# A four-layer convolution kernel: the last layer's filters generated in 128x32 tiles and rearranged through memory, and the gate of layer 2 folded into its 1x1 filter

## The edit

In `fuse1` the sums over `sc` are split between VectorE (map 0) and ScalarE (map 1). The gate is multiplied into the 1x1 filter by one 128x128 matmul against a diagonal matrix for each `b2`; the filter is then accumulated in the same PSUM tile as the mixture, with one addition to x by VectorE instead of two and no gating by ScalarE. The matmuls of a chunk are 128x64 tiles that write the two halves of the partitions, there are four PSUM tiles in turn instead of two, and the loops are unrolled. In `dynamic3` the generation is split in 6 groups of four 128x32 tiles, each of which writes its own 32 partitions; a copy from PSUM covers 128 partitions as before, with 6 copies instead of 24. The result then goes to a new DRAM tensor in four DMAs, and once all of them have landed comes back in four DMAs that spread it over the partitions.

```diff
@@ -1628,30 +1628,26 @@
     sc, xn, x, st = k["sc"], k["xn"], k["x"], k["small"]
     S = {n: signal(k, "fuse_" + n) for n in
-         ("v", "pe", "act", "steps", "mix_ps", "mixed", "gated", "added", "gsteps")}
+         ("v", "pe", "act", "steps", "pooled", "mix_ps", "mixed", "diag", "scaled_ps", "scaled", "gsteps")}
     pool4, gm = st[:, 0:4], st[:, 4:6]
     h8, lg, wts = st[0:8, 8:12], st[0:4, 12:14], st[0:4, 16:18]
...
     g1, g2, gate = st[0:32, 20:24], st[0:32, 24:28], st[:, 28:32]
     mixw = k["mixw"]
-    gx = [k["arena"][:, CH * i:CH * i + CH] for i in range(2)]
-    p_mix = [ps[:, 512 * (1 + i):512 * (1 + i) + CH] for i in range(2)]
-    p_red = [ps[:, 512 * (6 + i):512 * (6 + i) + CH] for i in range(2)]
-
-    def turns(eng):
-
-        for b2 in range(2):
-            with eng.Fori(0, CPI // 2) as i:
-                for par in range(2):
-                    yield b2, i * 2 + par, i * 2 + (par + b2 * CPI + 1), par
+    diag = [k["arena"][:, 128 * i:128 * i + 128] for i in range(2)]
+    crg = [k["arena"][:, 128 * (2 + i):128 * (2 + i) + 128] for i in range(2)]
+    spare = k["arena"][:, 512:512 + PIX]
+    p_crg = [ps[:, 512 * i:512 * i + 128] for i in range(2)]
+    p_mix = [ps[:, 512 * (2 + i):512 * (2 + i) + CH] for i in range(4)]
 
     with nc.Block() as block:
...
             step = Chain(v, S["steps"])
             v.memset(k["mixw_flat"], 0.0)
-            step(v.tensor_reduce(pool4, sc.rearrange("p h (b n) -> p (h b) n", b=2), AX.X, ALU.add))
+            step(v.tensor_reduce(pool4[:, 0:2], sc[:, 0, :].rearrange("p (b n) -> p b n", b=2), AX.X, ALU.add))
             step(v.tensor_tensor(gm, k["stats"][:, 0:2], k["stats"][:, 10:12], ALU.mult))
+            v.wait_ge(S["pooled"], 2)
             v.tensor_scalar(pool4, pool4, 1.0 / PIX, None, ALU.mult).then_inc(S["v"], 1)
 
...
@@ -1671,17 +1667,21 @@
                                        None, ALU.mult)
             last.then_inc(S["v"], 1)
-            v.wait_ge(S["act"], 5)
-            v.sem_inc(S["added"], 2)
-            for b2, r, n, par in turns(v):
-                v.wait_ge(S["mix_ps"], n)
-                xs = x[:, bass.ds(r * CH + b2 * PIX, CH)]
-                v.tensor_tensor(xs, xs, p_mix[par], ALU.add).then_inc(S["added"], 1)
-                v.wait_ge(S["added"], n + 2)
-                v.wait_ge(S["gated"], n)
-                v.tensor_tensor(xs, xs, gx[par], ALU.add).then_inc(S["mixed"], 1)
-                v.wait_ge(S["mixed"], n + 2)
-                v.bn_stats(k["bn_parts"][:, b2, bass.ds(r, 1), :].rearrange("p a e -> p (a e)"), xs)
+            for b2 in range(2):
+                v.wait_ge(S["gsteps"], 4)
+                v.tensor_scalar(diag[b2], k["ident"][:, :], st[:, 36 + b2:37 + b2], None, ALU.mult).then_inc(S["diag"], 1)
+            for b2 in range(2):
+                v.wait_ge(S["scaled_ps"], b2 + 1)
+                v.tensor_copy(crg[b2], p_crg[b2]).then_inc(S["scaled"], 1)
+            v.wait_ge(S["gsteps"], 5)
+            for n in range(2 * CPI):
+                b2, r = divmod(n, CPI)
+                v.wait_ge(S["mix_ps"], n + 1)
+                xs = x[:, CH * n:CH * n + CH]
+                v.scalar_tensor_tensor(xs, p_mix[n % 4], st[:, 38 + b2:39 + b2], xs, ALU.add, ALU.add)\
+                    .then_inc(S["mixed"], 1)
+                v.wait_ge(S["mixed"], n + 1)
+                v.bn_stats(k["bn_parts"][:, b2, r, :], xs)
 
         @block.tensor
...
@@ -1699,19 +1699,31 @@
             pe.wait_ge(S["act"], 4)
             pe.matmul(ps[:, 3584:3588], k["gp3T"][:, :], g2, start=True, stop=True).then_inc(S["pe"], 1)
+            for b2 in range(2):
+                pe.wait_ge(S["diag"], b2 + 1)
+                pe.matmul(p_crg[b2], k["crW"][:, :], diag[b2], start=True, stop=True).then_inc(S["scaled_ps"], 1)
             pe.wait_ge(S["v"], 4)
-            pe.wait_ge(S["act"], 5)
-            pe.sem_inc(S["mixed"], 2)
-            for b2, r, n, par in turns(pe):
-                pe.wait_ge(S["mixed"], n)
+            for n in range(2 * CPI):
+                b2, r = divmod(n, CPI)
+                pe.wait_ge(S["scaled"], b2 + 1)
+                if n >= 4:
+                    pe.wait_ge(S["mixed"], n - 3)
                 for h in range(2):
-                    pe.matmul(p_mix[par], mixw[:, 2 * h + b2, :], sc[:, h, bass.ds(r * CH + b2 * PIX, CH)],
-                              start=(h == 0), stop=(h == 1))
-                pe.matmul(p_red[par], k["crT"][:, :], xn[:, bass.ds(r * CH + b2 * PIX, CH)],
-                          start=True, stop=True).then_inc(S["mix_ps"], 1)
+                    own = slice(64 * h, 64 * h + 64)
+                    pe.matmul(p_mix[n % 4][own, :], mixw[:, 2 * h + b2, own], sc[:, h, CH * n:CH * n + CH],
+                              start=True, stop=False, skip_group_check=True)
+                for h in range(2):
+                    own = slice(64 * h, 64 * h + 64)
+                    mm = pe.matmul(p_mix[n % 4][own, :], crg[b2][:, own], xn[:, CH * n:CH * n + CH],
+                                   start=False, stop=True, skip_group_check=True)
+                mm.then_inc(S["mix_ps"], 1)
 
         @block.scalar
         def _(act):
+            for b2 in range(2):
+                act.activation(spare, sc[:, 1, PIX * b2:PIX * b2 + PIX], ACT.Identity, accum_out=pool4[:, 2 + b2:3 + b2])\
+                    .then_inc(S["pooled"], 1)
+                act.wait_ge(S["pooled"], b2 + 1)
             act.wait_ge(S["pe"], 1)
             act.activation(g1[:, 0:2], ps[0:32, 1024:1026], ACT.Relu, bias=k["gpb1"][:, 0:1])
...
@@ -1735,12 +1747,6 @@
             act.activation(st[:, 38:40], st[:, 36:38], ACT.Copy,
                            scale=k["vec"][:, VC["cr_b"]:VC["cr_b"] + 1]).then_inc(S["gsteps"], 1)
-            act.wait_ge(S["gsteps"], 5)
-            for b2, r, n, par in turns(act):
-                act.wait_ge(S["mix_ps"], n)
-                act.wait_ge(S["mixed"], n)
-                act.activation(gx[par], p_red[par], ACT.Identity, scale=st[:, 36 + b2:37 + b2],
-                               bias=st[:, 38 + b2:39 + b2]).then_inc(S["gated"], 1)
 
 
...
@@ -2175,26 +2181,26 @@
 def dynamic3(nc, k):
 
+
     ps, x, xp, d = k["psum"], k["x"], k["xp"], k["dram"]
     A = k["arena"]
     QC = C // 4
     w2, b2t = weights3(k)
-    n_w = QC * TAPS * C
+    n_w = QC * TAPS * C // 4
     at = COLS + TAPS * C
     gen = A[:, at:at + n_w]
...
     at += 2 * TAPS * C
     hb = A[:, at:at + NB]
-    hbd = A[:, at + NB:at + NB + 128]
+    hbd = A[:, at + NB:at + NB + 32]
     gm = k["small"][:, 4:6]
     N_G = n_w // CH
     S = {n: signal(k, "dyn_" + n) for n in
-         ("steps", "pooled", "h_ps", "hbd", "gen_ps", "gen_act", "gen_v", "moved0", "moved1", "wb",
+         ("steps", "pooled", "h_ps", "hbd", "gen_ps", "gen_act", "gen_v", "kept", "moved0", "moved1", "wb",
           "conv_ps", "added", "stored")}
     p_g = [ps[:, 512 * i:512 * i + CH] for i in range(4)]
     p_c = [[ps[:, 512 * (4 + 2 * par + h):512 * (4 + 2 * par + h) + CH] for h in range(2)] for par in range(2)]
-    w3 = [w.rearrange("p (g n) -> p g n", n=CH) for w in w2]
     g3 = gen.rearrange("p (g n) -> p g n", n=CH)
 
...
@@ -2203,19 +2209,25 @@
     def chunk(b2, i, c):
         return slice((2 * i + c) * CH + b2 * PIX, (2 * i + c) * CH + b2 * PIX + CH)
+
+    def part(g, j):
+        at = n_w * (j % 2) + CH * g
+        return w2[j // 2][:, at:at + CH]
 
     with nc.Block() as block:
...
             sp.wait_ge(S["gen_act"], N_G // 2)
             sp.wait_ge(S["gen_v"], N_G // 2)
+            for j in range(4):
+                sp.dma_start(k["gen3"][:, j, :], gen[32 * j:32 * j + 4 * NB, :]).then_inc(S["kept"], 16)
+            sp.wait_ge(S["kept"], 16 * 4)
             for b2 in range(2):
                 for h in range(2):
-                    for q in range(4):
-                        b = 2 * h + b2
-                        sp.dma_start(wb[64 * h + QC * q:64 * h + QC * q + QC, b2, :, :],
-                                     gen[32 * q + b:32 * q + b + 1, :]
-                                     .rearrange("a (c t o) -> a c t o", c=QC, t=TAPS)).then_inc(S[f"moved{b2}"], 16)
+                    b = 2 * h + b2
+                    sp.dma_start(wb[64 * h:64 * h + 64, b2, :, :].rearrange("p t o -> p (t o)"),
+                                 k["gen3"][4 * b:4 * b + 4, :, :].rearrange("q j (c n) -> (q j c) n", n=TAPS * C))\
+                        .then_inc(S[f"moved{b2}"], 16)
             for b2, i, n in pairs:
                 for e, (h, c) in enumerate(four):
...
@@ -2235,7 +2247,10 @@
                 if g >= 4:
                     pe.wait_ge(S[("gen_act", "gen_v")[g % 2]], g // 2 - 1)
-                pe.matmul(p_g[g % 4], hbd, w3[g // (2 * CPI)][:, g % (2 * CPI), :], start=True, stop=True).then_inc(S["gen_ps"], 1)
+                for j in range(4):
+                    mm = pe.matmul(p_g[g % 4][32 * j:32 * j + 32, :], hbd, part(g, j), start=True, stop=True,
```

(17 more changed lines are left out.)

## The program it belongs to

```python
# L1: two deformable convolutions s0, s1 of x, mixed per image, plus a gated 1x1 convolution
s0 = deform_conv(x, conv3x3(x, off_w0, off_b0), dw0, db0)
s1 = deform_conv(x, conv3x3(x, off_w1, off_b1), dw1, db1)
cat_pool = jnp.concatenate([s0, s1], axis=1).mean(axis=(2, 3), keepdims=True)
h = jax.nn.relu(conv1x1(cat_pool, wg_w1, wg_b1))
wts = jax.nn.softmax(conv1x1(h, wg_w2, wg_b2), axis=1)
fused = wts[:, 0:1] * s0 + wts[:, 1:2] * s1
g = x.mean(axis=(2, 3), keepdims=True)
...
g = jax.nn.sigmoid(conv1x1(g, gp_w3, gp_b3))
x_reduced = conv1x1(x, cr_w, cr_b)
return fused + x_reduced * g

# L3: a 3x3 convolution whose 64x64x3x3 filters are generated for each image
pooled = jnp.mean(x, axis=(2, 3))
h = jax.nn.relu(pooled @ W1.T + b1)                # 32 hidden values for each image
w = (h @ W2.T + b2).reshape(B, O, C, K, K)
return jax.vmap(conv_one)(x, w)

# the whole
x = x + L0(gn(x)); x = x + L1(gn(x)); x = x + L2(gn(x)); x = x + L3(gn(x))
```

## Where the time went without the edit

| | before |
|---|---|
| median of 3 runs | 1517.17 us (1516.56 to 1517.31) |
| profiled execution, its own time | 1518.79 us |
| its span | 1517.0 us |
| mean granted TensorE clock | 0.91 |
| busy: PE / DVE / ACT / POOL | 1226.1 (81%) / 1058.5 (70%) / 637.0 (42%) / 418.1 us (28%) |
| first instruction of `fuse1` to the first after it | 890.08 to 935.58 us |
| first instruction of `dynamic3` to the end of the span | 1445.86 to 1517.0 us |
| DMA `out_x<-x_sb`, 96 KB, issue to landing | 2.2 us |
| DMA `arena_sb<-pixel_major`, 120 KB, issue to landing | 2.3 us |
| DMA `arena_sb<-arena_sb`, 36 KB, issue to landing | 3.7 us |

### Its profile

How to read it: one execution, slowest core, us unless ns; L and a number is a source line. 1 busy time by engine, 2 the same in 40 slices (tenths; PEclk the granted TensorE clock), 3 DMA queues, 4 the chain that set the end, 5 groups by cost and what they waited for, 6 DMA issues and landing times. The chain is left out here.

```text
span 1517.0 us, 32058 instructions
## 1 busy us (share of the span) xinstructions
PE 1226.1 (81%) x13604; PEld 605.8 (40%) x13604; DVE 1058.5 (70%) x1310; ACT 637.0 (42%) x1003; POOL 418.1 (28%) x272
## 2 busy tenths in 40 slices
PE   3860089959499999999999958879999999999558
PEld 1430077734134444444444434423333333334233
DVE  2679935568678888888888856864666767676623
ACT  1534035345345555555555524514444444445410
POOL 2001011222100000000000001118888888888400
PEclk9985599979589999999999978779999999999779
DMA  4100000002100000000000000400000000000132
GB/s 81 17 1 0 0 3 3 2 27 58 40 14 28 27 28 27 28 27 28 26 18 25 28 2 0 125 1 1 1 1 2 1 2 2 2 1 2 50 37 64
DMA packets 29071, 31.50 MB, mean 21 GB/s; under 512 B 19340, under 2 KB 21837, under 8 KB 28157
## 3 DMA queue, kind: packets, MB, share of 16 engines
q1 hardware_dynamic: 28925, 29.41, 7.8%
HBM read 21.07 MB, written 5.35 MB: 17 GB/s over the span
## 5 line engine op out<-in xcount | busy, mean ns | idle before, releaser
L2072 POOL TENSOR_TENSOR arena_sb<-arena_sb 128x768 f32<-128x768 f32 x168 | 323.0, 1923 | 121.6 <-ACT arena_sb L2033 101.1
L2087 DVE TENSOR_REDUCE arena_sb<-ps 128x4 f32<-128x1536 f32 x108 | 188.6, 1758 | 129.4 <-PE ps L1929 128.1
L2033 ACT ACTIVATE arena_sb<-ps 128x768 f32<-128x768 f32 x216 | 174.8, 810 | 243.1 <-PE ps L1962 241.0
L1476 PE MATMUL ps<-xp_sb,arena_sb 32*120 32x384 f32 x1728 | 207.0, 549 | 25.0 <-DVE arena_sb L1583 21.9
L1588 DVE TENSOR_TENSOR arena_sb<-ps,arena_sb 120x768 f32<-120x768 f32 x216 | 206.8, 957 | 8.2 <-DVE arena_sb L1583 0.8
L1962 PE MATMUL ps<-arena_sb 33*64 33x384 f32 x1728 | 187.5, 502 | 11.3 <-ACT arena_sb L2033 5.4
L1494 PE MATMUL ps<-arena_sb 120*64 120x216 f32 x1536 | 182.3, 359 | 0.0
L1974 PE MATMUL ps<-arena_sb 64*64 64x384 f32 x1728 | 168.0, 488 | 3.4 <-ACT arena_sb L2040 3.4
L1546 ACT ACTIVATE arena_sb<-ps 120x384 f32<-120x384 f32 x216 | 105.9, 490 | 148.7 <-PE ps L1476 148.7
L1583 DVE COPY arena_sb<-ps 120x384 f32<-120x384 f32 x216 | 120.4, 558 | 43.6 <-PE ps L1476 40.7
L1765 POOL MEMSET arena_sb<- 128x64 f32 x1 | 0.2, 151 | 544.8 <-POOLq L210 544.8
(11 more groups left out here) (228 smaller groups left out, 1478.0 us busy)
## 6 DMA issues: line engine op xcount, KB each, us to landing
arena_sb<-pixel_major SPq DMA_DIRECT2D x96, 120.0 KB, 2.3
pixel_major<-arena_sb SPq DMA_DIRECT2D x24, 108.0 KB
x_sb<-in_x SPq DMA_DIRECT2D x4, 576.0 KB, 9.1
arena_sb<-arena_sb SPq DMA_DIRECT2D x8, 288.0 KB, 6.0
xn_sb<-in_W SPq DMA_DIRECT2D x1, 2304.0 KB, 8.1
arena_sb<-in_W SPq DMA_DIRECT2D x1, 2304.0 KB, 8.2
out_x<-x_sb SPq DMA_DIRECT2D x24, 96.0 KB, 2.2
arena_sb<-arena_sb SPq DMA_DIRECT2D x16, 36.0 KB, 3.7
```

What stands on the lines that cost most here:

```text
L1476: mm = pe.matmul(out, k["spr"][32 * row:32 * row + 32, q, :], hat[32 * row:32 * row + 32, slot, :], start=True, stop=True)
L2033: act.activation(pt[g % SLOTS].rearrange("p (h n) -> p h n", h=2), p_scores(g), ACT.Exp)\
L2072: pool.tensor_tensor(acc, first, pt[g % SLOTS], ALU.add).then_inc(S["pool_added"], 1)
L2087: v.tensor_reduce(part.rearrange("p (a u j) -> p a u j", a=3, u=NB)[:, a, :, jc], p_m(m), AX.X, ALU.max)\
```

## Timing with the edit

Run time went down by 1.4%.

The kernel takes 1496.51 us (median of 4 runs, 1494.35 to 1497.53) against 1517.24 us before: a ratio of 0.986, 95% interval 0.9843 to 0.9877, or 20.7 us less. The forecast was 1495.2 us. The profiled execution after took 1497.53 us.

A forecast was written before the change was run, and what follows sets the result against it. TensorE was taken to bound layer 2's loop, and both stretches to stand alone between barriers. Layer 2's minus 12.5 and layer 4's minus 10.4 sum to minus 22.9; with a microsecond left over, 1495.2 us. No range given.

The forecast's parts named there:

- the loop: Layer 2, first mixing matmul to last statistics: bounded by TensorE, overlapping tile pairs cut 27.8 us to about 18.3, 9.5 less.
- the generation: Layer 4: six groups of four overlapping tiles, mostly at half clock, take about 5.5 us instead of 17.43, minus 11.9.
- the split reduction: Layer 2: the 9.75 us reduction, split evenly over VectorE and ScalarE, takes about 4.9 us, so 4.9 go.
- the longer way to the first mixing matmul: Layer 2: diagonal, a matmul and a copy between the gate and the first mixing matmul cost about 1.9 us more.
- the way through memory: Layer 4: four issues, a landing store, two issues and another landing take about 9.8 us against 8.3, plus 1.5.
- reserve: Whole kernel: a microsecond left for things not listed, set against the summed gain of 22.9 us.
- The way to the other side: Both layers: 128-row tiles don't overlap, memory trip costs 6 us more; about 1521 us; no chance given.

## Review

### Why the prediction was right

**The main cause.** Tiles that use only some of the array's columns ran at the same time, and TensorE bounded both stretches. In layer 2 a chunk went from three full matmuls (1.94 us) to two pairs of 128x64 tiles (1.29 us); in layer 4, 24 full matmuls in 17.43 us became six groups of four 128x32 tiles in 7.06 us. With the mixing put back to full width and all else kept, the loop took 26.84 us instead of 18.18; with the generation put back, it took 18.74 us instead of 7.06. These two differences add up to 20.3 us, as much as the whole change gains (20.7); 0.9 us of them belong to a rise of TensorE's clock that came later with the mixing at full width. What else changed about cancels: the split reduction saved 4.8 us and the lighter loop 1.0, the longer way to the first mixing matmul cost 2.15, the way through memory 1.42, and later rises of TensorE's clock in layer 4 about 1.9. The kernels' own times say the same less sharply: the gain fell to 14.2 us with the mixing at full width, and to 9.3 with the generation. While TensorE stayed at full width, the fewer additions and the missing gating gave at most 1 us, and the 18 fewer copies out of PSUM nothing. Of the three matmuls of a chunk in layer 2, the two of the mixture (one for each half of the images) had half of their columns at zero and became one slot; the 1x1 filter uses all its columns, and as a pair of tiles still takes one. The page TensorEngine Tiling (Array Packing) of the Trainium skill, under Tiling Modes, lists 128x64 as two and 128x32 as four tiles that work independently; the traces agree, with pairs 0.65 us apart at 2.4 GHz where one full matmul takes 0.645.

**Layer 2, term by term.** The split reduction was forecast to save 4.9 us and saved 4.80 (10.65 to 5.85 us from the start of the block to the scaled means). The way from there to the first mixing matmul, longer by the diagonal, its matmul and a copy, was forecast at +1.9 and came to +2.15 (6.76 to 8.91). The loop was forecast at 18.3 us, 9.5 less, and took 18.18, 9.64 less. Together -12.3, against -12.5 forecast; with this rewrite alone the kernel was 12.3 us faster. Here the mechanism and the sizes were right.

**Layer 4, the term that was mis-sized.** The prediction took "about 5.5" us for the generation; it was 7.06. The overlap was right; the term mis-sized is the share at the low clock. The prediction says only "mostly at half clock", and 5.5 us is what 3.4 us at 1.2 GHz give, the time in the trace of the kernel before; in the trace after it was about 6 us, all but the last microsecond of the stretch. The numbers close: 24 tiles in six groups are 3.87 us at 2.4 GHz (6 x 0.645), half of 6 us comes on top, and 0.2 us to fill and drain. Over six traces the time at 1.2 GHz lay between 3.4 and about 6 us, in either form of the matmul, so that a range and not a number belonged there. What sets it within that spread wasn't settled. The same spread made the unchanged convolution 0.63 us longer, which the prediction's sum has at nothing.

**The way through memory.** Forecast 9.8 us, measured 9.81, +1.42 against the direct copies. That the total fits is luck, for its parts were off both ways. An issue was taken at 0.58 us, and the sum counts four for the stores and two for the loads, 3.5 us; the time from the first store's issue to the last one's was 1.54 us, and one load's issue of 0.46 us came before the one that was waited for. Against that the last store landed 4.84 us after its issue, not 2.5 to 3, and the load 2.82 us after its own, where the sum leaves about 3.5. The nearest DMAs on record before were 96 KB to memory and 120 KB from it (`pixel_major` lies in memory too, so not everything stayed on the chip before), which landed in 2.2 and 2.3 us; this store is 144 KB, from 16 partitions, with three others just ahead of it. Why it is slower wasn't tried. The direct copies' 8.3 us were read with a small slip that doesn't change the sum: the 3.70 us to landing hold the eighth issue, and one of the seven ahead of it took 0.77 us.

**The sum.** -12.3 and -8.4 are -20.7 in the two stretches; the rest of the program differed by -0.6 between the traces, which is no more than its scatter (its longest stretch, normalisation and layer 3, the same code in all six traces, took 497.6 to 499.8 us). The forecast was -22.9 with a microsecond of reserve against it. The low clock took 2.2 us more than forecast (1.5 in the generation, 0.63 in the convolution), and the reserve covered less than half of that.

**The way to the other side.** The prediction's strongest rival was that tiles of 128 rows don't overlap, with a kernel of 1521 us. They overlap, and the traces show it directly. Its price was too high in any case: it has 6 us more for the way through memory, without working and against the 1.5 of the prediction's own sum, and the measured 1.42. With the two measured differences put back, 1496.5 + 20.3, the kernel would take about 1517 us (an estimate), as long as before.

### What to carry to other kernels

Where TensorE sets the pace and a weight matrix is half or three quarters zeros or unused columns, column tiles give back that share (24 slots became six in the generation), and the rows to check are the start times of consecutive tiles. Work taken from VectorE or ScalarE in such a loop is worth next to nothing until TensorE stops being last: 1 us here. It still has to leave: VectorE's three operations of 0.56 us would have filled a loop of 1.29 us a chunk (argued from the rows, not tried); the two that are left, 0.62 and 0.56 us, nearly do. A short dense stretch that follows an idle TensorE may pass almost wholly at half clock, as 6 of 7.06 us did here, so cost it at 1.2 GHz and not by a rise seen in one trace.

### What was not expected of the hardware

The time from the first dense matmul to the granted clock's rise, after some 9 us or more of near idleness, lay between 3.4 and about 6 us over six traces; the same 24 full matmuls had 3.4 us in one and 4.7 to 5.0 in another, the same 24 tiles 4.5 to 6.2 us in three. A store of 144 KB from 16 partitions to memory, the last of four, landed 4.74 to 4.84 us after its issue in all four traces that have it, while the load of the same size back to 64 partitions landed in 2.82 to 2.99 us.
